# Unread products in the idle places of TensorE, in a four-layer attention and RWKV chain

## The edit

A helper `fill` issues n products of the identity with itself into a part of a PSUM bank that is free at that moment and that later real work overwrites; nobody reads them. They are put in front of the waits for normalised tiles in the turns of the norms (in the first norm of layer 1 also around waits for earlier steps of the two norms in a row), in the first heads of two attentions, in front of the transposes of key chunks 1 and 3 of every third and fourth head of a group in the two 32-wide attentions (from the second group on), between the first products of each RWKV layer, and before its last products and its end. The real work is unchanged.

```diff
+        def fill(pe, tile, n, at_=0):
+
+            for _ in range(n):
+                nc.tensor.matmul(tile[:, at_ * P:(at_ + 1) * P], ident[:, :], ident[:, :], start=True, stop=True)
+
         def pe_turn(pe, tag, src, what, wait, matrix=None):
 
             for c in range(C):
                 tile = take(pe, what, tag, c)
                 for t in range(C):
-                    wait(pe, c, t)
+                    wait(pe, c, t, tile)
                     m = nc.tensor.transpose(tile[:, t * P:(t + 1) * P], src[:, t, c * P:(c + 1) * P],
                                             (ident if matrix is None else matrix)[:, :])
                 m.then_inc(*tile_ready.reach(what, tag, c))
 
+        FILL = {'ln1': (2, 2, 3, 4), 'ln2': (0, 0, 0, 0), 'ln3': (0, 0, 7, 3)}
+        for l in (2, 3):
+            FILL |= {f'a{l}': (0, 0, 7, 3), f'f{l}': (6, 6, 6, 3)}
+
         def pe_norm_turn(pe, tag, src):
-            def wait(pe, c, t):
+            def wait(pe, c, t, tile):
                 if c == 0:
+                    if (tag, t) == ('ln1', 0):
+                        fill(pe, tile, 3)
+                        pe.wait_ge(*dve_done.when('moments', 'ln0', 3))
+                        fill(pe, tile, 5)
+                        pe.wait_ge(*pool_done.when('rstd', 'ln0', 3))
+                        fill(pe, tile, 4)
+                        pe.wait_ge(*pool_done.when('x0', 2))
+                        fill(pe, tile, 5)
+                        pe.wait_ge(*dve_done.when('moments', tag, 0))
+                        fill(pe, tile, 5)
+                        pe.wait_ge(*pool_done.when('rstd', tag, 0))
+                    fill(pe, tile, FILL[tag][t], t)
                     pe.wait_ge(*dve_done.when('xn', tag, t))
             pe_turn(pe, tag, src, 'lnT', wait)
...
                 first, final = (vg % 2 == 0, vg % 2 == 1) if A.shared else (True, True)
+                if t == 0 and n in (1, 2):
+                    fill(pe, ps[:, OBANK, :], 6 - 2 * n)
+                if t == 2 and n == 0:
+                    fill(pe, ps[:, OBANK, :], 5)
                 if n < A.heads and i == 0:
                     pe.wait_ge(sems[f'stack{g % 2}'], stack_total(A, g))
...
                         for kc in pair:
+                            if not A.shared and mg >= 1 and mi in (2, 3) and kc % 2:
+                                pe.wait_ge(*act_done.when('context', t, vg))
+                                fill(pe, ps[:, OBANK, :], 3)
                             tile = take(pe, 'pT', t, m, kc)
...
             for fc in range(C):
+                fill(pe, ps[:, 1, :], (3, 2, 3, 0)[fc])
                 mixer(0, fc)
...
             parts_wait(pe, f'fk_{l}')
+            fill(pe, ps[:, 0, :], 7)
             for fc in range(C):
                 pe.wait_ge(*dve_done.when('xk2_lo', l, fc))
...
             pe.wait_ge(*act_emptied.when('fr', l, C - 1))
+            if l == 3:
+                fill(pe, ps[:, RING0, :], 5)
```

## The computation

```python
# layer 0: cross-attention, 32 query heads 16 wide over 8 key heads, then a layer norm
x = norm(softmax(q @ k.T * 0.25 + mask) @ v @ Wo + bo + x) * gamma + beta
# layer 1: 16 heads of 32
x = x + self_attention(norm(x) * ln1_s + ln1_b)        # scores * mask - 10000 * (1 - mask)
x = x + cross_attention(norm(x) * ln2_s + ln2_b, ctx)
x = x + gelu((norm(x) * ln3_s + ln3_b) @ w1 + b1) @ w2 + b2     # 512 -> 2048 -> 512
# layers 2 and 3: RWKV
xa = norm(x) * ln1_w + ln1_b
...                                  # five mixed inputs, decay, a recurrence over 512 tokens, group norm
x1 = x + og * g @ Wo.T
xc = norm(x1) * ln2_w + ln2_b
x = x1 + sigmoid(xr2 @ Wfr.T) * (square(relu(xk2 @ Wfk.T)) @ Wfv.T)
```

## The kernel as it stood

| what | value |
|---|---|
| time, median of 3 runs | 4139.7 us (4137.18 to 4140.56) |
| time of the profiled execution | 4149.18 us |
| its span | 4147.4 us |
| TensorE (PE) busy | 3717.0 us, 90% |
| VectorE (DVE) busy | 2623.6 us, 63% |
| ScalarE (ACT) busy | 2149.6 us, 52% |
| GpSimd (POOL) busy | 1650.5 us, 40% |
| mean granted TensorE clock | 0.954 |
| granted clock, us 1552 to 1558 (norm before the MLP) | 0.55 |
| granted clock, us 1642 to 1654 (norm before RWKV layer 2) | 0.84, 0.87 |
| granted clock, us 1084 to 1096 (first heads of the 16-wide attention) | 0.70, 0.74 |
| granted clock, us 1750 to 1762 (within the recurrence) | 0.95, 0.77 |

### Profiler output for the unedited kernel

The page is one execution under the profiler, slowest core; times in us unless marked ns, Lnnn a source line. Parts: engine busy times, 40 slices in busy tenths (PEclk is TensorE's granted clock), DMA queues, the critical chain, the costliest instruction groups (busy, mean ns, idle before and its releaser), DMA issues. The chain is left out here.

```text
span 4147.4 us, 66284 instructions
## 1 busy us (share of the span) xinstructions
PE 3717.0 (90%) x24448; PEld 2274.3 (55%) x24448; DVE 2623.6 (63%) x5691; ACT 2149.6 (52%) x4272; POOL 1650.5 (40%) x1849
## 2 busy tenths in 40 slices
PE   7988899898898889999988888998998889899898
PEld 4544575645554457464655445656465454565556
DVE  4765736766676573676667657467666765646766
ACT  5755743433675574343466657334347575733434
POOL 3554443222455445322245444422325544542232
PEclk9999999999998999999999999999999999999999
DMA  4032220202303222020320412211022032221102
GB/s 137 17 95 71 82 81 26 77 11 78 110 16 96 70 82 81 22 81 11 110 77 15 120 54 83 72 40 63 22 102 80 29 106 56 77 71 42 61 25 109
DMA packets 94528, 275.81 MB, mean 67 GB/s; under 512 B 25472, under 2 KB 25984, under 8 KB 73088
## 3 DMA queue, kind: packets, MB, share of 16 engines
q1 hardware_dynamic: 94208, 271.58, 20.4%
HBM read 201.24 MB, written 4.19 MB: 50 GB/s over the span
## 5 line engine op out<-in xcount | busy, mean ns | idle before, releaser
L813 POOL TENSOR_SCALAR probs<-probs,row_inv 128x512 f32<-128x512 f32 x1024 | 693.0, 692 | 643.6 <-DVE row_inv L728 643.5
L672 ACT ACTIVATE probs<-probs,row_max 128x512 f32<-128x512 f32 x1024 | 733.6, 726 | 129.4 <-DVE row_max L744 128.3
L567 PE MATMUL ps<-ident,probs 128*128 128x128 f32 x4096 | 608.9, 290 | 173.4 <-ACT pT L666 147.2
L567 PEld LDWEIGHTS ps<-ident,probs 128*128 128x128 f32 x4096 | 478.8, 147 | 383.7 <-ACT pT L666 210.7
L666 ACT ACTIVATE pT<-ps 128x512 f32<-128x512 f32 x768 | 430.5, 602 | 113.0 <-PE ps L567 112.3
L377 PE MATMUL ps<-mix,wring 128*128 128x512 f32 x1024 | 477.5, 603 | 5.0 <-DMA wring<-in_blocks_dram 3.4
L542 PE MATMUL ps<-kstack,qstack 96*128 96x512 f32 (+1 forms) x1024 | 380.2, 466 | 19.0 <-DVE row_max L744 10.4
L744 DVE CUSTOM_DVE_ANT_0 probs<-ps,maskA 128x512 f32<-128x512 f32 x512 | 329.3, 681 | 43.9 <-PE ps L542 43.9
L744 DVE CUSTOM_DVE_ANT_0 probs<-ps,neg 128x512 f32<-128x512 f32 x512 | 340.6, 685 | 8.8
L377 PEld LDWEIGHTS ps<-mix,wring 128*128 128x128 f32 x1024 | 193.9, 192 | 204.2 <-issue 184.8
L1543 POOL TENSOR_TENSOR hinv<-hvar,minus_half 128x32 f32<-128x32 f32 x24 | 146.2, 6093 | 378.8 <-DVE hvar L1263 378.8
(11 more groups left out here) (178 smaller groups left out, 7022.5 us busy)
## 6 DMA issues: line engine op xcount, KB each, us to landing
wring<-in_blocks_dram SPq DMA_DIRECT2D x151, 1024.0 KB, 5.2
qstack<-hi SPq DMA_DIRECT2D x256, 64.0 KB, 2.0
kstack<-hi SPq DMA_DIRECT2D x256, 64.0 KB, 2.0
maskA<-in_mask_dram SPq DMA_DIRECT2D x9, 1024.0 KB, 7.6
rows<-in_rows_dram SPq DMA_DIRECT2D x8, 1024.0 KB, 5.9
qstack<-hi SPq DMA_DIRECT2D x256, 32.0 KB, 2.0
qstack<-lo SPq DMA_DIRECT2D x128, 64.0 KB, 2.0
kstack<-lo SPq DMA_DIRECT2D x128, 64.0 KB, 2.0
```

What stands on the lines that cost most here:

```text
L567: ins = nc.tensor.transpose(tile[:, qc * P:(qc + 1) * P], probs[:, m % PSLOTS, qc, kc * P:(kc + 1) * P], ident[:, :])
L672: nc.scalar.activation(p, p, ACT.Exp, bias=row_max[:, n % PSLOTS, qc:qc + 1], scale=-1.0, accum_out=row_sum[:, n % PSLOTS, qc:qc + 1]).the ...
L813: nc.gpsimd.tensor_scalar(p, p, row_inv[:, (n - 1) % PSLOTS, qc:qc + 1], 1.0, ALU.mult, ALU.mult)\
```

## On the chip

About level: a run takes 0.26% less time than it did.

The changed kernel takes 4124.06 us (median of 22 runs, 4111.77 to 4141.11) against 4136.43 us for the kernel before (22 runs, 4120.35 to 4145.61): ratio 0.9974, 95% interval 0.9963 to 0.9985. It is faster by 12 us or 0.26%, where 52 to 56 us had been forecast. Single executions of either kernel spread over 25 to 29 us, more than the difference, so the two profiled ones (4149.18 and 4111.77 us) lie at opposite ends and their totals must not be compared; their stages can be.

A forecast was written before the change was run, and what follows sets the result against it. TensorE, 90% busy, was taken to set the end over most stages. Regaining 16 us a sample around norms and sample start plus 6 in attentions, less 8 for fills, nets 14, 56 in all: 4,084 us, range 4,035 to 4,125.

The forecast's parts named there:

- the low clock prices real work on the path: Around the norms and at a sample's start, TensorE's real products run slow; the full clock gives back 16 us a sample.
- second norm of an RWKV layer: Transposes and first weight products behind this norm run at full clock: 3 us back in each of two RWKV layers.
- norm before the MLP: Full clock for the products behind this norm was to give back 2.5 us a sample.
- norms before the first attention: Full clock for the products behind this place was to give back 4 us a sample.
- both norms before RWKV mixing: Full clock behind the norms before the two RWKV mixings was to give back 2.5 us a sample together.
- start of a sample: Full clock at the start of each sample was to give back 1 us.
- both 32-wide attentions, products regained: TensorE idles in small waits and the clock sags; with half the sags gone, 6 us a sample come back.
- fills that delay: Charge of 8 us a sample: 6 for attention fills delaying the next transposes, 2 for fills overrunning elsewhere.
- Idle places lie around the norms, and fills fit in: TensorE waits for VectorE's normalised tiles around the norms; ahead of a wait, fills fit into 1.5 to 1.9 us of idleness.
- if half of these sags vanish, 6 us of real products come back: In the attentions TensorE idles 12.6 us of 90 and the clock sags; halving the sags returns 6 us a sample.
- The price of a fill: A fill is a 128-column product costing about 0.16 us, like a full-clock transpose; 72 attention fills take some 12 us a sample.
- The named way to a slower time: Clock drops as before in most places, fills run at 0.3 us each, attention loses 8 us a sample: 4,170 us.

## Looking back

### Why the prediction was right in direction and wrong in size

The prediction said 4,084 us, 14 us a sample or 56 us in all faster, in a range of 4,035 to 4,125. The measured gain is 12.4 us for the launch, 4124.06 against 4136.43 us: the right direction, about a fifth of the size, and a time at the slow end of the range.

**The main cause.** TensorE's clock did come back, from 385 to 98 us of low clock, but most of that time wasn't on the path: outside the recurrences the stages became only 19.5 us shorter. The forecast timed TensorE's own instructions and let every microsecond saved on them reach the end. In the trace they run into the next wait for VectorE. Behind the second norm of RWKV layer 2, the 13 transposes are 1.2 us faster (1.86 for 3.03), but the first weight product begins only 0.24 us earlier, as it waits for VectorE. The full clock then shortens that product, so the second one begins 2.0 us earlier, and 0.75 us are left three steps later, as it now waits for VectorE's low parts. With that wait removed in both kernels (this product, the sigmoid gate's, fed from parts that were ready), 1.86 us were kept at that point. VectorE's own work behind it then took more than half, so over the launch this gave 4.6 us more. This was the step that failed: "the low clock prices real work on the path", 16 us a sample around the norms and at the start. The places below give back some 5.

By place, a place each:

| place | forecast us | measured us |
|---|---|---|
| second norm of an RWKV layer | 3 | 0.4 in layer 2 (1.6 in four), 0.4 to 0.8 in layer 3 |
| norm before the MLP | 2.5 | 0.15 |
| norms before the first attention | 4 | 1.9 to 2.2 |
| both norms before RWKV mixing | 2.5 | 0.14 to 0.19 each, 30 us behind the norm; lost in the scatter of the recurrence |
| start of a sample | 1 | 1.7 |
| both 32-wide attentions, products regained | 6 | about 0.8 (3.2 in the launch, with the last group's fills left out) |
| fills that delay | -8 | -1.3 in the tail of an attention, in five of eight |

- *Idle places lie around the norms, and fills fit in:* right. Waiting for normalised tiles fell from 126.2 to 23.9 us, and the norms' own stages stayed at 342 us.
- *The first attention's norm gives back most:* right, at half the size. There the products behind need only ScalarE's output, so TensorE's 2 us stay until the last head of the attention; there the fills cost 1.3 us of them in two of the four samples. The start of a sample, where weights and data are there already, gave more than forecast.
- *MLP:* the step failed. 23.6 us at the lower clock went, 0.6 us came: its first products need low parts that VectorE makes one by one, and TensorE now waits 7.5 us for them (0.5 before).
- *Attentions:* the step "if half of these sags vanish, 6 us of real products come back" failed. With the attention fills alone, low clock there fell by 47 us and the stages changed by +1.1 us; without the fills of the last group of heads it fell by 24.6 us and the stages by 3.2 us. In the changed kernel TensorE's lead of 2 us stays within 0.5 us from the start of the first attention to its last head, as it would if the softmax on VectorE and ScalarE set the pace until there.
- *The price of a fill:* taken from a transpose, 0.16 us; it is 0.25 (1.50 us for six). It mattered little, as waits hid it; 6 us a sample of delay were charged to the attentions, where the trace shows 1.3 us, at the last group of heads alone. Without that group's fills the two stages were 4.3 us shorter. So a gain of 6 us and a charge of 6 us were both far too large and cancelled by luck; the whole miss lies in the 16 us.
- *The named way to a slower time* (the clock drops as before) didn't come.

The Trainium skill, TensorE: Matmul & The Clock Gate, section "HAM oscillation — how this bites in real kernels", prices throttled time as half lost, time x (1 - 1.2/2.4). By that rule the 287 us removed would be 143 us, and the 235 of them outside the recurrences 117 us. The runs show 19 (19.5 by the stages outside the recurrences, 19.2 between both kernels with the same 32 short products ahead): the rule doesn't hold for this kernel, where most slow stretches end in a wait for another engine.

**The remaining 7 us.** The stages outside the recurrences say 19.5 us, the medians 12.4. With 32 short products ahead of both kernels the difference was 19.2 us. With 40 full-width ones ahead of the kernel before alone, which by its first scores had cost no time, that kernel took 11 us more (ratio 1.0030, 1.0011 to 1.0049). So about 7 of the 19 us are most likely masked by a layout of the old kernel, the place of its instructions in TensorE's stream, that happens to be favourable; with intervals of 5 to 8 us either way on each comparison no more can be said. Estimated from the medians less the other stages, the recurrences take 1349 us in the kernel before, 1356 in the changed one, 1358 to 1360 in six others, and 1367 in the changed kernel without its fills in the 32-wide attentions. What in the layout does it is open: 256 instructions more, a whole packet by the estimate, left it 10 us slower (-2 to 14).

### What to carry to other kernels

Before pricing a slow clock, follow the sped-up engine to its next wait and ask what ends it: slow time is worth something only where TensorE's own work is what the next step waits for last, and here the removal of 235 us of slow time outside the recurrences was worth 19 us. Put such fills where the work behind depends on TensorE alone, and leave them out of the last steps of a pipeline, where nothing hides them (1.3 us for twelve records here). When a change adds instructions and its effect is under half a per cent, also time both kernels with the same harmless instructions ahead of them, and compare stages between marks, not the totals of two executions.

### What the runs showed of the hardware

- Moving TensorE's instructions made the old kernel about 10 us slower, 0.25%: +11.1 us with 40 products ahead, +9 and +10 (their delay taken off) with 32 and 64. The changed kernel lost 2 us with 32.
- In the recurrences TensorE at times idles though nothing that the profile shows holds it ("issue"). Before, ahead of the small products of two lines (total, times, longest):

```profile
PE ps L974 <- issue: 9.7, 5, 3.0
...
PE ps L992 <- issue: 5.7, 3, 2.2
```

  and after:

```profile
PE ps L1021 <- issue: 3.7, 2, 1.9
...
PE ps L1003 <- issue: 3.1, 2, 1.5
```

  The places differ from sample to sample and from run to run, and the clock falls behind some: one such pause of 2.98 us at 1752 us and the stretch behind it (granted clock 0.77 in us 1756 to 1762) made TensorE 4.9 us later in the second sample of the kernel before than in the changed one. The profile's instruction queue moved 3.21 MB in 196 packets before and 3.44 MB in 210 after, 16.4 KB each. The Trainium skill, Runtime: NRT & Kernel Launch, section "Instruction fetch mechanics", says that instructions come in blocks of 16 KiB, 256 instructions, and that crossing into a block is mostly hidden. The packet size agrees. The traces show that a few crossings aren't hidden: in the eleven traces of this case TensorE has 97 such pauses, 6 to 11 a launch, and every one ends 1.2 to 1.6 us after the end of a packet of the instruction queue, though in the recurrences these packets come 13 us apart on average. So TensorE there waited for its instructions. Why a given packet comes late, and whether one layout has it more often, stays open.
- Short products didn't raise the clock while they ran, and each cost as much as a long one before the clock rose. At the start of the launch 64 records of 8 columns took 13.80 us, 0.21 us apart from the first to the last. Records of 128 columns began 0.21 us apart as well in their first 3 us and 0.11 apart from then on, and the clock's record starts there, at 17.6 us, with 1.00. Behind the 64 short records it starts with 1.00 only at 34.6 us, and the first eight real records took 6.65 us, where they took 3.60 behind the 128-column ones.
